# Self attention: row sums divided out after the attention product instead of before the transposes

**Trace summary.** How to read it: one execution, slowest core, us unless ns; L and a number is a source line. 1 busy time by engine, 2 the same in 40 slices (tenths; PEclk the granted TensorE clock), 3 DMA queues, 4 the chain that set the end, 5 groups by cost and what they waited for, 6 DMA issues and landing times. The chain is left out here.

```text
span 2601.3 us, 45341 instructions
## 1 busy us (share of the span) xinstructions
PE 2458.8 (95%) x13712; PEld 1832.1 (70%) x13712; DVE 1596.1 (61%) x4103; ACT 1242.8 (48%) x2684; POOL 1002.4 (39%) x1235
## 2 busy tenths in 40 slices
PE   7889999889999999999998899999999999999997
PEld 4557777567676667667675567776688888888885
DVE  3288788777766666676767477878644433443442
ACT  1155555358777787878778355454321111111110
POOL 0024445456656566665765334444301100110111
PEclk9999999999999999999999999999999999999998
DMA  9611222333333242323323113123411101110110
GB/s 275 175 58 61 82 75 83 110 107 93 79 93 107 57 116 66 89 77 97 103 74 110 43 43 107 62 85 100 132 61 54 53 9 44 52 52 0 52 37 17
DMA packets 129476, 207.43 MB, mean 80 GB/s; under 512 B 39902, under 2 KB 40671, under 8 KB 129263
## 3 DMA queue, kind: packets, MB, share of 16 engines
q1 hardware_dynamic: 118591, 170.77, 22.7%
q0 software_dynamic: 10240, 33.56, 3.5%
q10 hardware_dynamic: 432, 0.59, 0.1%
HBM read 115.87 MB, written 38.65 MB: 59 GB/s over the span
## 5 line engine op out<-in xcount | busy, mean ns | idle before, releaser
L1512 DVE CUSTOM_DVE_ANT_0 s_scores<-s_ps_score,s_mask_add 128x512 f32<-128x512 f32 x512 | 333.5, 685 | 249.5 <-PE s_ps_score L1595 239.0
L1375 POOL TENSOR_SCALAR s_probs<-s_probs,s_inv 128x512 f32<-128x512 f32 x512 | 348.8, 695 | 261.6 <-DVE s_inv L1519 260.9
L1417 ACT ACTIVATE s_probs<-s_scores,s_low_score 128x512 f32<-128x512 f32 x512 | 366.7, 721 | 67.8 <-DVE s_low_score L1512 49.1
L1426 ACT COPY s_probs_t<-s_ps_turn 128x512 f32<-128x512 f32 x512 | 272.3, 583 | 133.7 <-PE s_ps_turn L1605 133.6
L1780 ACT ACTIVATE m_hid<-m_ps_hid,m_b 128x512 f32<-128x512 f32 x128 | 88.3, 690 | 511.1 <-PE m_ps_hid L106 473.8
L873 POOL TENSOR_TENSOR x_probs<-x_probs,x_inv 128x308 f32<-128x308 f32 x256 | 198.3, 778 | 326.0 <-DVE x_inv L981 324.3
L1605 PEld LDWEIGHTS s_ps_turn<-ident,s_probs 128*128 128x128 f32 x2048 | 232.3, 141 | 107.8 <-POOL s_probs L1375 49.8
L1605 PE MATMUL s_ps_turn<-ident,s_probs 128*128 128x128 f32 x2048 | 272.7, 276 | 27.6 <-ACT s_probs_t L1426 23.5
L1809 DVE CAST m_hh<-m_hid 128x512 fp32r<-128x512 f32 x128 | 57.0, 445 | 360.8 <-ACT m_hid L1780 360.8
L923 ACT ACTIVATE x_probs<-x_scores 128x308 f32<-128x308 f32 x256 | 117.9, 461 | 333.9 <-DVE x_scores L993 333.7
L106 PE MATMUL m_ps_hid<-k_xh,k_w 128*128 128x512 f32 x768 | 251.9, 394 | 3.6 <-ACT m_hid L1780 2.4
(11 more groups left out here) (169 smaller groups left out, 5126.0 us busy)
## 6 DMA issues: line engine op xcount, KB each, us to landing
s_stack<-s_high_part SPq DMA_DIRECT2D x506, 64.0 KB, 2.0
x_after_cross<-k_res POOLq DMA_DIRECT2D x64, 256.0 KB, 2.4
norm_x<-x_after_cross SPq DMA_DIRECT2D x16, 1024.0 KB, 7.6
k_res<-x_after_cross SPq DMA_DIRECT2D x16, 1024.0 KB, 6.6
s_stack<-s_with_cos SPq DMA_DIRECT2D x253, 64.0 KB, 2.0
p_w<-L_xcond_adaLN_W SPq DMA_DIRECT2D x9, 1024.0 KB, 14.5
norm_x<-x SPq DMA_DIRECT2D x8, 1024.0 KB, 5.4
k_res<-x SPq DMA_DIRECT2D x8, 1024.0 KB, 5.3
```

The lines of the kernel that those rows point to most:

```text
L1375: pool.tensor_scalar(tile, tile, inv[:, n % PR:n % PR + 1], 0.0, ALU.mult, ALU.add).then_inc(probs_done.sem, 1)
L1417: act.activation(probs[:, n % PR, :], scores[:, n % 2, :], ACT.Exp, bias=low_score[:, n % PR:n % PR + 1], scale=-1.0, accum_out=sums[:, n ...
L1426: act.copy(probs_t[:, r, 2 * i:2 * i + 2, :], turn_ps[i][:, :].rearrange("p (c n) -> p c n", c=2)).then_inc(turned_out.sem, 1)
L1512: dve.tensor_tensor_reduce(scores[:, n % 2, :], score_ps[n % 2][:, :], mask_add[:, 2 * half + n % 2, :], 1.0, BIG, ALU.add, ALU.min, low_s ...
```

**Starting point.**

- median of 3 runs: 2602.94 us (2599.96 to 2603.51)
- profiled execution: 2603.0 us, span 2601.3 us, mean granted clock 0.982
- busy, whole span: PE 95%, PEld 70%, DVE 61%, ACT 48%, POOL 39%
- self attention, scores of L1595: from about 560 to 1460 us of the span

**Reference program.**

```python
s = jnp.einsum('bqhd,bkhd->bhqk', q, k) * scale
s = jnp.where(mask, s, jnp.finfo(s.dtype).min)
a = jax.nn.softmax(s, axis=-1)
return jnp.einsum('bhqk,bkhd->bqhd', a, v)
```

**Change tried.** The exponentials are turned as they are. The row sums of a slot are kept (4 heads x 2 tiles), and once per slot VectorE takes their reciprocals, each written 32 times side by side ([P, 2, HG, HD], 256 elements per partition, from a broadcast input). TensorE turns these in two transposes into the free half of the attention bank, just ahead of the slot's product; VectorE copies them to SBUF and multiplies them into the product as it takes it out of PSUM. GpSimd's multiply, the reciprocal of each tile and ScalarE's copy of the product are gone.

```diff
@@ -1162,7 +1162,8 @@
         stack_in = [count(f"stack_in{w}", 12 * NG, 16) for w in range(2)]
-        scored, masked, exped, inverted, probs_done = (count(x, 2 * HS) for x in ("scored", "masked", "exped", "inverted", "probs_done"))
+        scored, masked, exped = (count(x, 2 * HS) for x in ("scored", "masked", "exped"))
+        inverted, inv_out = (count(x, 2 * NG) for x in ("inverted", "inv_out"))
         turned, turned_out = count("turned", 2 * HS), count("turned_out", 2 * HS)
@@ -1178,7 +1179,8 @@
         scores = sb("scores", [P, 2, S])
-        low_score, sums, inv = sb("low_score", [P, PR]), sb("sums", [P, PR]), sb("inv", [P, PR])
+        low_score, sums = sb("low_score", [P, PR]), sb("sums", [P, 2, HG, 2])
+        inv, inv_rows = sb("inv", [P, 2, HG, HD]), sb("inv_rows", [P, S // 2])
         probs = sb("probs", [P, PR, S])
@@ -1343,7 +1345,7 @@
             pool.wait_ge(k.cleared, 1)
-            for q in (sin_done, roped, probs_done, added):
+            for q in (sin_done, roped, added):
                 pool.sem_inc(q.sem, q.credit)
@@ -1368,12 +1370,6 @@
 
-            def tail(b, s):
-                for n in (2 * s, 2 * s + 1):
-                    tile = probs[:, n % PR, :]
-                    wait_apart(pool, inverted.sem, inverted.at(b, n + 1))
-                    pool.tensor_scalar(tile, tile, inv[:, n % PR:n % PR + 1], 0.0, ALU.mult, ALU.add).then_inc(probs_done.sem, 1)
-
             def project_out(b, t):
@@ -1382,12 +1378,12 @@
 
-            schedule(pool, nothing, nothing, 1, nothing, tail, nothing, nothing, nothing, dense_out, norm_in, norm, nothing, nothing, nothing, nothing, nothing, project_out, nothing)
+            schedule(pool, nothing, nothing, 1, nothing, nothing, nothing, nothing, nothing, dense_out, norm_in, norm, nothing, nothing, nothing, nothing, nothing, project_out, nothing)
 
...
             act.wait_ge(k.cleared, 1)
-            for q in (norm_full, value_out, exped, turned_out, att_out):
+            for q in (norm_full, value_out, exped, turned_out):
                 act.sem_inc(q.sem, q.credit + (KC if q is norm_full else 0))
@@ -1410,12 +1406,14 @@
             def head(b, s):
+                slot, r = s // HG, s % HG
                 act.wait_ge(turned.sem, turned.at(b, 2 * s - PR + 2))
+                if r == 0:
+                    act.wait_ge(inverted.sem, inverted.at(b, slot - 1))
                 for n in (2 * s, 2 * s + 1):
                     act.wait_ge(masked.sem, masked.at(b, n + 1))
-                    act.wait_ge(inverted.sem, inverted.at(b, n + 1 - PR))
                     act.activation(probs[:, n % PR, :], scores[:, n % 2, :], ACT.Exp, bias=low_score[:, n % PR:n % PR + 1], scale=-1.0,
-                                   accum_out=sums[:, n % PR:n % PR + 1]).then_inc(exped.sem, 1)
+                                   accum_out=sums[:, slot % 2, r, n % 2:n % 2 + 1]).then_inc(exped.sem, 1)
 
@@ -1425,12 +1423,6 @@
 
-            def attended_out(b, slot, par):
-
-                act.wait_ge(attended.sem, attended.at(b, slot + 1))
-                half = slot % 2 * (S // 2)
-                act.copy(att[:, slot // 2, half:half + S // 2], att_ps[:, 0:S // 2]).then_inc(att_out.sem, 1)
-
             def weights():
@@ -1443,13 +1435,13 @@
 
-            schedule(act, weights, nothing, LAG, head, tail, nothing, attended_out, nothing, dense_out, nothing, nothing, norm_out, norm_high, nothing, nothing, nothing, nothing, first_stack)
+            schedule(act, weights, nothing, LAG, head, tail, nothing, nothing, nothing, dense_out, nothing, nothing, norm_out, norm_high, nothing, nothing, nothing, nothing, first_stack)
 
...
             for q in (cos_done, shuffled, qk_high, qk_low,
-                      masked, inverted, gated_done):
+                      masked, inverted, inv_out, gated_done, att_out):
                 dve.sem_inc(q.sem, q.credit)
@@ -1513,10 +1505,20 @@
             def tail(b, s):
-                for n in (2 * s, 2 * s + 1):
-                    dve.wait_ge(exped.sem, exped.at(b, n + 1))
-                    dve.wait_ge(probs_done.sem, probs_done.at(b, n + 1 - PR))
-                    dve.reciprocal(inv[:, n % PR:n % PR + 1], sums[:, n % PR:n % PR + 1]).then_inc(inverted.sem, 1)
+                slot, r = s // HG, s % HG
+                if r == HG - 1:
+                    dve.wait_ge(exped.sem, exped.at(b, 2 * s + 2))
+                    dve.wait_ge(attended.sem, attended.at(b, slot))
+                    dve.reciprocal(inv[:, :, :, :], sums[:, slot % 2, :, :].rearrange("p r j -> p j r").unsqueeze(3).broadcast_to([P, 2, HG, HD])
+                                   ).then_inc(inverted.sem, 1)
+
+            def attended_out(b, slot, par):
+
+                half = slot % 2 * (S // 2)
+                dve.wait_ge(attended.sem, attended.at(b, slot + 1))
+                dve.tensor_copy(inv_rows[:, :], att_ps[:, S // 2:S]).then_inc(inv_out.sem, 1)
+                dve.wait_ge(inv_out.sem, inv_out.at(b, slot + 1))
+                dve.tensor_tensor(att[:, slot // 2, half:half + S // 2], att_ps[:, 0:S // 2], inv_rows[:, :], ALU.mult).then_inc(att_out.sem, 1)
 
@@ -1527,7 +1529,7 @@
 
-            schedule(dve, weights, next_weights, 1, head, tail, nothing, nothing, nothing, dense_out, norm_in, norm, nothing, nothing, norm_low, qk_split, nothing, project_out, first_mask)
+            schedule(dve, weights, next_weights, 1, head, tail, nothing, attended_out, nothing, dense_out, norm_in, norm, nothing, nothing, norm_low, qk_split, nothing, project_out, first_mask)
 
@@ -1596,7 +1598,7 @@
             def tail(b, s):
-                pe.wait_ge(probs_done.sem, probs_done.at(b, 2 * s + 2))
+                pe.wait_ge(exped.sem, exped.at(b, 2 * s + 2))
                 for i in range(2):
@@ -1611,6 +1613,9 @@
                 pe.wait_ge(att_out.sem, att_out.at(b, slot))
+                pe.wait_ge(inverted.sem, inverted.at(b, slot + 1))
+                for j in range(2):
+                    pe.transpose(att_ps[:, S // 2 + j * P:S // 2 + (j + 1) * P], inv[:, j, :, :].rearrange("p r d -> p (r d)"), k.ident[:, :])
                 for ch in range(KC):
```

**Outcome.** Slower: a run takes 2.8% more time than it did.

The kernel became slower: 2673.84 us median (2671.01 to 2680.68) against 2602.35, ratio 1.028 with 95% interval 1.0259 to 1.0301, or about +71.5 us. The profiled execution took 2673.21 us, span 2671.5 us, mean granted clock 0.977.

A forecast was written before the change was run, and what follows sets the result against it. TensorE was taken to set the pace in self attention, busy 96.40 of 100 us. Transposes 16.5 plus new wait 32 minus 8 given back made about +41 us, so 2644 us, with 2614 to 2684 holding it 8 times in 10.

The forecast's parts named there:

- the long reciprocal on VectorE: Self attention, VectorE: inverting 256 elements per slot was the larger price, landing between the masks of two heads.
- GpSimd's multiplies: Self attention: 348.8 us of GpSimd work, but TensorE waited only 3.4 us; removing it gives back about 3 us.
- The move of the product's copy from ScalarE to VectorE: Self attention: taking the attention copy off ScalarE gives back perhaps 5 us more.
- Two transposes per slot: Self attention, TensorE: 0.26 us per slot, 16.5 us over 64 slots, nearly all on the path.
- The reciprocal's length: VectorE, 256 elements per slot: 2.2 to 2.5 us, extrapolated at about 9 ns per further element.
- Copy and multiply: VectorE, taking the product from PSUM: an estimated 0.8 us added per slot.
- VectorE's gain: Self attention: net added VectorE work of about 2.1 us per slot, some 135 us in all.
- its busy share: VectorE in self attention: goes from about 65 to over 80 percent busy.
- TensorE's new wait: Self attention: with two score buffers TensorE stalls when VectorE falls behind, 0.5 us per slot, 32 us.
- The way to a faster kernel that was named: Self attention: waits for ScalarE vanish, transposes hide in them, reciprocal fits VectorE's idle time; about 2592 us, faster given 0.05.

**Why the prediction was right, and where its sum was off.**

The forecast was slower, about 2644 us, with the long reciprocal on VectorE as the largest price; the kernel took 2673.84 us, in the upper part of the stated 2614 to 2684. The main cause, shown: the reciprocal of 256 elements per slot (four heads of the same 256 queries) on VectorE, placed in the step in which VectorE first waits for the attention product of the slot before and copies and multiplies it. With a reciprocal of 8 elements and the spreading done by GpSimd, the rest of the change kept, the kernel took 2618.01 us against 2599.87 before, so that one instruction holds about 53 of the 71.5 us. With the same long instruction one step later it took 2637.17 us against 2598.75, two steps later 2628.85 us: about 33 and 41 us are the place.

- GpSimd's multiplies were held to be off the path, since TensorE waited 3.4 us for them. Right: with only the removals made (and the product not normalised), 2596.79 us against 2599.87, about 3 us for all removals.
- The move of the product's copy from ScalarE to VectorE was to bring 5 us more. It brought none that shows: together with the removals it gave the 3 us, and TensorE's wait for ScalarE's copies of turned tiles stood at 21.1 us there, 23.5 us before.
- Two transposes per slot were priced at 16.5 us, nearly all on the path. Right: with them left out the kernel took 2655.91 us, +56.0 us, so they cost 15.5 us.
- The reciprocal's length was extrapolated from 1 and 4 elements to 2.2 to 2.5 us. It was 1.75 us. Rows at four sizes give 150 ns for 1, 197 for 8, 947 for 128 and 1747 for 256 elements, from the last two 6.25 ns per element; a slope of 9 ns, read from 28 ns between two short instructions, was about half too steep. Copy and multiply took 423 and 425 ns, as priced. VectorE's gain was 102 us in the stage, not 135, also because its own norm passes became shorter (below), and its busy share went from 68 to 73 percent, not over 80.
- The term that was mis-sized is TensorE's new wait, put at 0.5 us per slot, 32 us. The reciprocal cost 53 us, or 0.83 us per slot, though the instruction was shorter than assumed. What was missing is that the step into which it falls begins late. In the timeline after, from 994 to 1002 us, VectorE is first idle for 2.23 us until the attention product ends, and only then starts copy, multiply, masks, split and reciprocal, which end some 5.5 us later; the idle time could not be used by what stands behind it. The weight loads of the scores waited 52.7 us for masks, against 6.6 before, 6.7 with the short reciprocal, 15.9 with the long one a step later and 6.3 two steps later. (The 52.7 us are no account of the 53: weight loads can wait while a matmul runs.)
- The price was counted as wait alone. Against the kernel with the short reciprocal the self attention is 58 us longer (960 against 902), but TensorE's idle time only 24 us (71 against 47), 0.38 us per slot; the other 34 us are longer busy time.
- Part of that busy time goes with the clock. The mean granted clock of the self attention fell from 0.99 to 0.97, and was 0.99 again with the short reciprocal and with the long one two steps later. Over windows of 10 us, what was missing to the full clock adds up to 25.5 us after (about 12 of them from 1464 to 1504 us, where the last sequence runs out), against 6.9 before, 10.3 with the short reciprocal and 10.2 with the long one two steps later; so up to an estimated 15 of the 34 us go with it, and how much of it turned into time no run separates. The rest of the 34 stays open. At 1004 to 1014 us the granted clock was 0.83, right after TensorE had stood still 0.52 and 1.00 us, and the same dense matmuls took 0.63 us there against 0.39 on either side. The Trainium skill, "TensorE: Matmul & The Clock Gate", Part 1, says that this clock has two rates, half and full, and follows how busy the engine has been. In this stretch the trace fits, as TensorE had been busy 8.51 of the 10 us before; it is no proof, as after 1094 to 1104 us, with the same 8.51, the clock stayed at 1.00.
- The way to a faster kernel that was named, the transposes hiding in TensorE's waits for ScalarE, did not come about: those waits largely stayed (18.4 us after, 23.5 before), and the transposes cost nearly their full length.

Added up: -3.1 for the removals, +21.2 for transposes, copy and multiply with a short reciprocal (18.1 + 3.1), +53.4 for the long reciprocal, in sum +71.5. Of the 21.2, 15.5 are the transposes, measured beside the long reciprocal; the remaining 6 were not taken apart and are hardly clear of the noise. That the place hurts is shown by the two runs with the reciprocal later. That it hurts because VectorE starts that step late, behind its wait for the product, is read from the timeline and from the waits: with the reciprocal a step later the wait ahead of the product's copy was 109.6 us against 116.0, and 33 us came back all the same; only with the second step did it fall to 83.8, for 8 us more. An order that puts the product's copy elsewhere was not tried.

**What to carry to other kernels.**

Invert the few sums first and spread them afterwards, with a copy on an idle engine: 8 reciprocals cost 197 ns and 256 cost 1747, and here the difference was 53 of 71.5 us. When an instruction is added to an engine that looks half idle, look at where in its order the idle time lies, and do not put the work into the step that starts late behind a wait: the same instruction one step on cost 33 us less, and two steps on, nearer ahead of the next wait, 41 us less, with nothing else changed. And removing 349 us of work from an engine for which the pace setter waits 3 us was worth about 3 us.

**What the runs showed of the hardware that was not expected.**

VectorE's reciprocal has a slope of 6.25 ns per element per partition ((1747 - 947) / 128) on top of about 150 ns. The Trainium skill, "VectorE: DVE Perf Modes", "First, the fixed hardware budget", gives its divide a repeat count of 8 and its specifications a clock of 0.96 GHz; if an element took eight cycles, 256 would take an estimated 2.1 us. The measured 1.75 us decides, and is shorter: 9 ns per element between 1 and 4 elements had seemed to agree with eight cycles, 6.25 ns over the full length does not.

With GpSimd's multiplies gone, some of VectorE's passes over SBUF became shorter. The norm's pass, before and then after (groups of the self attention):

```profile
L507 DVE TENSOR_SCALAR norm_x<-norm_x,norm_mv,norm_rstd 128x512 f32<-128x512 f32 x28 | 33.3, 1229 | 0.0
```

```profile
L507 DVE TENSOR_SCALAR norm_x<-norm_x,norm_mv,norm_rstd 128x512 f32<-128x512 f32 x30 | 21.7, 766 | 0.0
```

The cast of 128x512 went from 484 to 422 ns. The mask's read from PSUM stayed at 683 ns (685 before), and so did the subtraction of two SBUF tiles behind the cast, at 692 ns both times. The Trainium skill, "Trainium Architecture — The Big Picture", "What this means for kernel authors", says that VectorE and GpSimd share a pair of SBUF ports and hold it one at a time; the rows agree in part: the passes that became clearly shorter read and write SBUF, but not every such pass did. With only the removals made the norm's pass took 786 ns, so the shortening goes with them and not with what was added; GpSimd's multiplies were not taken away by themselves, so the link was not isolated. It moved little here: with all removals made the kernel gained 3 us.
